# A graph attention layer: the attention logits, and the attention vectors folded into W, with stationary and moving operands swapped

## The chip, the core and the metric

The kernel runs on one core of a Trainium2 chip. The metric is the device time of one execution in microseconds (us). TensorE (PE in the profile) multiplies a stationary operand, brought in by a weight load (PEld), with a moving one that streams past it into PSUM. VectorE (DVE), ScalarE (ACT) and GpSimd (POOL) work on SBUF and PSUM; SyncE (SP) issues most DMAs here. Each engine has its own instruction stream, and semaphores tie them together.

## The reference

A graph with 3125 nodes of 1024 features and 50000 edges goes through a graph attention layer with 4 heads of 256 columns, then through a linear layer on block-quantised operands. Cut to what matters here:

```python
xn = layernorm(x)                                 # 3125 x 1024
xp = (xn @ W).reshape(N, 4, 256)
a_src = einsum('nhc,hc->nh', xp, att_src)         # the attention logits, 3125 x 4
a_dst = einsum('nhc,hc->nh', xp, att_dst)         # and 3125 x 4
e = leaky_relu(a_src[src] + a_dst[dst], 0.2)      # one per edge and self loop, per head
alpha = segment_softmax(e, dst)
x = x + relu(segment_sum(xp[src] * alpha, dst) + bias)
x = x + quantised_linear(layernorm(x), weight, bias)
```

The logits don't need xp: with the attention vectors folded into W, `wa = W @ [att_src | att_dst]` (1024 x 8), they are `xn @ wa` (3125 x 8).

## The kernel before, in words

The program is four stages, each a block of five instruction streams written out by hand (some parts as hardware loops), with a barrier between two blocks. The change lies in the first, `normalise`, from 0 to about 137 us of the span. No scheduler and no table sets the order: the work stands on each engine as the code has it.

W comes in eight chunks of 128 rows. For each, PE turns eight 128x128 blocks with transposes (`turn_w`, L699) into PSUM `tr_ps`, ACT copies them to `wT` (L644), and PE applies the attention columns (`apply_w`, L707): `att_cols` block of 128x8 as the weights, the turned block of 128x128 as the moving operand, eight products summed into 8 rows of `lg_ps`. So wa comes out lying on its side, as `waT`, 8 rows of 1024; ACT keeps each piece (`keep_wa`, L638). At the end eight small transposes (L719) turn `waT` upright into `small_ps`, and ACT copies that to `wa` (L651). PE then turns `largest` (L755), for which DVE waits (L505) before its turns over the tiles.

Then 25 tiles of 128 nodes. For a tile DVE makes the moments (L520 to L538), and a one-hot `hot_lo` (L486) of 17 columns of edge destinations for a histogram that rides along; ACT normalises (L618) and copies the turned tile from PSUM to `xnT` (L627), which SyncE also stores to DRAM; PE does, in one `turn`, the eight transposes of the next tile (L727), 17 matmuls of the histogram (`counts`, L740, bfloat16: `hot_lo` of 128x128 as weights, 32 columns moving), and the eight float32 matmuls of the logits (`logit`, L733): a block of `wa` of 128x8 as the weights, a block of `xnT` of 128x128 moving, into 8 rows of `lg_ps`. ACT keeps them in `logitsT` (L632). DVE may write the next `hot_lo` only when the histogram matmuls two tiles back are done (`lo_free`), and PE's logits of a tile wait for `xnT_ready`.

Behind the last tile stand a few small matmuls (L774 to L782), the last logits, and 25 small transposes (L787) that turn `logitsT` upright into `small_ps`; ACT copies them to `logits` (L677) and sends them to DRAM as `d_node` (L681). SyncE meanwhile stores the sources' low digits, `d_lo` (L416), and waits for the landing before the barrier (L257).

Of the kernel before, what the change touches and what calls it, by code (L numbers as in the profile page):

```python
# [18 lines left out]
ACT = mybir.ActivationFunctionType  # L19
AX = mybir.AxisListType  # L20

P = 128
N = 3125
D = 1024
E = 50000
HEADS = 4
C = D // HEADS
KC = D // P
TILES = -(-N // P)
# [214 lines left out]
def normalise(nc, maker, g):  # L244

    x, src, dst, W, att_src, att_dst = g["x"], g["src"], g["dst"], g["W"], g["att_src"], g["att_dst"]
    ident, logits = g["ident"], g["logits"]
# [9 lines left out]
    with ctx:  # L257
        sb, ps, sem = maker(ctx)
        att_row = sb("att_row", [2 * KC, P])

        att_cols = sb("att_cols", [P, KC, 2 * HEADS])
        waT = sb("waT", [2 * HEADS, D])
        logitsT = sb("logitsT", [2 * HEADS, TILES, P])
        wa = sb("wa", [P, KC, 2 * HEADS])
        digit = sb("digit", [P, HPAD], I32)

# [10 lines left out]
        wT = [room[:, (XS + j) * D:(XS + j + 1) * D] for j in range(2)]  # L277
        xnT = g["xnT"]
# [55 lines left out]
        wT_done = sem("wT_done")  # L334
        wT_kept = sem("wT_kept")
        wa_done = sem("wa_done")
        waT_kept = sem("waT_kept")
        wa_turned = sem("wa_turned")
        wa_kept = sem("wa_kept")
        logits_turned = sem("logits_turned")  # L340
        logits_kept = sem("logits_kept")
        hi_ready = sem("hi_ready")
        lo_ready = sem("lo_ready")
        lo_free = sem("lo_free")
# [263 lines left out]
        @block.scalar  # L608
        def _(act):
            def root(t, s):  # L610
                act.wait_ge(var_ready, t + 1)
                nc.scalar.activation(std[s][:, :], mv[s][:, 1:2], ACT.Sqrt).then_inc(std_ready, 1)

            def norm(t, j):
                act.wait_ge(rstd_ready, t + 1)

                act.wait_ge(tr_done, t + 1)
                nc.scalar.activation(xn[j % 2][:, :], xt[j][:, :], ACT.Identity, bias=shift[j % 2][:, :],  # L618
                                     scale=rstd[j % 2][:, :]).then_inc(xn_ready, 1)

            def tile(t, s, n):

                act.wait_ge(tr_done, t + 1 + SLOTS)
                act.wait_ge(lg_done, t + 1)
                if n is not None:
                    act.wait_ge(xnT_out[s], n)
                nc.scalar.activation(xnT[s][:, :, :].rearrange("p c n -> p (c n)"), tr_ps[s][:, :],  # L627
                                     ACT.Copy).then_inc(xnT_ready, 1)

            def keep(t, s):  # L630
                act.wait_ge(lg_done, t + 1 + SLOTS)
                nc.scalar.activation(logitsT[:, bass.ds(t, 1), :].rearrange("v o n -> v (o n)"), lg_ps[s][0:2 * HEADS, 0:P],  # L632
                                     ACT.Copy).then_inc(lg_kept, 1)


            def keep_wa(c):
                act.wait_ge(wa_done, c + 1)
                nc.scalar.activation(waT[:, c * P:(c + 1) * P], lg_ps[c % 2][0:2 * HEADS, 0:P], ACT.Copy).then_inc(waT_kept, 1)  # L638

            for c in range(KC):  # L640
                act.wait_ge(wT_done, c + 1)
                if c >= 2:
                    act.wait_ge(wa_done, c - 1)
                nc.scalar.activation(wT[c % 2][:, :], tr_ps[c % 2][:, :], ACT.Copy).then_inc(wT_kept, 1)  # L644
                if c >= 1:
                    keep_wa(c - 1)
                if c == KC // 2:
                    root(0, 0)
            keep_wa(KC - 1)
            act.wait_ge(wa_turned, 1)  # L650
            nc.scalar.activation(wa[:, :, :].rearrange("p c v -> p (c v)"), small_ps[:, 0:KC * 2 * HEADS], ACT.Copy).then_inc(wa_kept, 1)  # L651


            def turn(t, j, n, first=None):
                root(t + 1, (j + 1) % 2)
                norm(t, j)
                if first is None or first >= 1:
                    tile(t - 1, (j + 1) % 2, n)
                if first is None or first >= 2:
                    keep(t - 2, j % 2)  # L660

            for t in range(XS):
                turn(t, t, 16 if t == 3 else None, first=t)
            with act.Fori(1, TURNS) as i:
                for j in range(XS):

                    turn(XS * i + j, j, 16 * (2 * i + (j - 1) // 2))
            norm(TILES - 1, 0)
            tile(TILES - 2, 1, 16 * (TILES // 2 - 1))
            keep(TILES - 3, 0)  # L670
            tile(TILES - 1, 0, 16 * (TILES // 2))
            keep(TILES - 2, 1)
            keep(TILES - 1, 0)
            act.wait_ge(src_lo_turned, 1)
            nc.scalar.activation(lo_turned[:, :], hist_ps[:, :], ACT.Copy).then_inc(src_lo_kept, 1)
            act.wait_ge(logits_turned, 1)
            nc.scalar.activation(logits[:, :, :].rearrange("p t v -> p (t v)"), small_ps[:, 0:TILES * 2 * HEADS],  # L677
                                 ACT.Copy).then_inc(logits_kept, 1)

            act.wait_ge(logits_kept, 1)  # L680
            nc.scalar.dma_start(g["d_node"].rearrange("(t p) v -> p t v", p=P), logits[:, :, :]).then_inc(g["node_out"], 16)  # L681

        @block.tensor
        def _(pe):
# [16 lines left out]

            def apply_w(c):
                pe.wait_ge(wT_kept, c + 1)
                if c >= 2:
                    pe.wait_ge(waT_kept, c - 1)
                for n in range(KC):
                    last = nc.tensor.matmul(lg_ps[c % 2][0:2 * HEADS, 0:P], att_cols[:, n, :], wT[c % 2][:, n * P:(n + 1) * P],  # L707
                                            start=(n == 0), stop=(n == KC - 1))
                last.then_inc(wa_done, 1)

            turn_w(0)
# [1 line left out]
            for c in range(KC):  # L713
                if c + 1 < KC:
                    turn_w(c + 1)
                apply_w(c)
            pe.wait_ge(waT_kept, KC)
            for c in range(KC):
                last = nc.tensor.transpose(small_ps[:, c * 2 * HEADS:(c + 1) * 2 * HEADS], waT[:, c * P:(c + 1) * P],  # L719
                                           ident[0:2 * HEADS, 0:2 * HEADS])  # L720
            last.then_inc(wa_turned, 1)

            def tile(t, s):

                pe.wait_ge(xn_ready, t + 1 + XS)
# [4 lines left out]
            def logit(t, s):  # L730
                pe.wait_ge(xnT_ready, t + 1)
                for c in range(KC):
                    last = nc.tensor.matmul(lg_ps[s][0:2 * HEADS, 0:P], wa[:, c, :], xnT[s][:, c, :], start=(c == 0),  # L733
                                            stop=(c == KC - 1))
                last.then_inc(lg_done, 1)

# [44 lines left out]
            nc.tensor.matmul(tr_ps[1][:, 0:TILES], upper[:, :], count[:, :], start=True, stop=False)  # L781
            nc.tensor.matmul(tr_ps[1][:, 0:TILES], ones[:, :], cinc[:, :], start=False, stop=True).then_inc(cum_done, 1)  # L782
            logit(TILES - 1, 0)
            pe.wait_ge(w_powers, 1)
            pe.wait_ge(lg_kept, TILES)
            for t in range(TILES):
                last = nc.tensor.transpose(small_ps[:, t * 2 * HEADS:(t + 1) * 2 * HEADS], logitsT[:, t, :],  # L787
                                           ident[0:2 * HEADS, 0:2 * HEADS])
            last.then_inc(logits_turned, 1)


def project(nc, maker, g):
# [1293 lines left out]
```

## Time and profile before

| | |
|---|---|
| runs of the kernel | 1558.02 us median of 3 (1557.21 to 1558.68) |
| the profiled execution's own time | 1552.59 us |
| its span | 1550.8 us |
| busy in the span | PE 1382.0 us, PEld 960.2, DVE 1256.8, ACT 855.8, POOL 699.1 |
| granted share of TensorE's clock, mean | 0.965 |

How to read it: busy time of an engine is the union of its instructions; PEld is the weight loads, which lie beside PE's matmuls. The granted clock of a stretch is the share of 2.4 GHz that TensorE was given: 1.00 is 2.4 GHz, 0.50 is 1.2 GHz. A row of the timeline merges neighbouring instructions of one line; "x16" is how many, and its duration reaches from the first start to the last end. In the names the moving operand stands ahead of the weights: `lg_ps<-xnT,wa 128*8 128x128` has 128 rows by 8 columns as weights and 128x128 moving. A float32 matmul is two entries of a row, a 16-bit one or a transpose is one.

### The profile page before, as it was taken

The page shows a single profiled execution, that of the slowest core. Times are in us where ns is not written, and L with a number is a line of the kernel's source. Part 1 is how long each engine was busy: PE and PEld are TensorE (multiplying, and loading weights), DVE is VectorE, ACT ScalarE, POOL GpSimd, SP SyncE. Part 2 cuts the span into 40 slices and gives each one's busy share as a digit, 9 for nine tenths or more (in the row PEclk, how much of TensorE's full clock was granted, in tenths as well). Part 3 has the DMA queues.
Part 4 walks back from the last instruction along what each step waited for, and adds up shares of the span by engine and source line. Part 5 has one row for each costly group of instructions (what it writes and reads, how often), then busy time and mean ns, then how long its engine had stood idle before and what let it go on. Part 6 is the DMA issues. An engine that isn't in the chain of part 4 may idle for free. (4 is left out here: it accounts for less than half of the span.)

```text
span 1550.8 us, 36733 instructions
## 1 busy us (share of the span) xinstructions
PE 1382.0 (89%) x10949; PEld 960.2 (62%) x10949; DVE 1256.8 (81%) x2681; ACT 855.8 (55%) x2181; POOL 699.1 (45%) x630
## 2 busy tenths in 40 slices
PE   7997878888999867899999999999997099999997
PEld 5785444554444356788888888888886044444443
DVE  7887888888985277788888888888887899999990
ACT  3665111111234377788888888888885334434421
POOL 1002601000126078776776676767664244444441
PEclk9998999999999989999999999999999589999999
DMA  6774754442345278989898999999997546666633
GB/s 221 267 276 145 251 172 142 141 142 91 123 170 185 96 262 273 320 312 337 310 347 313 333 326 335 326 322 325 332 327 264 174 136 170 176 180 181 156 73 47
DMA packets 111652, 351.84 MB, mean 227 GB/s; under 512 B 24594, under 2 KB 24866, under 8 KB 111324
## 3 DMA queue, kind: packets, MB, share of 16 engines
q0 software_dynamic: 69504, 223.72, 43.8%
q1 hardware_dynamic: 38716, 126.30, 23.7%
q10 hardware_dynamic: 3360, 0.91, 0.2%
q8 instruction: 39, 0.64, 0.2%
q14 instruction: 33, 0.27, 0.1%
HBM read 307.14 MB, written 68.88 MB: 242 GB/s over the span
## 5 line engine op out<-in xcount | busy, mean ns | idle before, releaser
L1684 PE MATMUL sum_ps<-xg,wgt 128*128 128x256 f16 x5280 | 598.9, 273 | 55.6 <-ACT wgt L1656 27.5
L1656 ACT ACTIVATE wgt<-hot,tables 128x128 f16<-128x128 f16 x1760 | 544.1, 388 | 102.7 <-DVE hot L1595 63.7
L1684 PEld LDWEIGHTS sum_ps<-xg,wgt 128*128 128x128 f16 x5280 | 500.4, 98 | 117.8 <-issue 34.8
L1571 POOL DMA_INDIRECT xg<-d_xp,tables x432 | 431.0, 998 | 180.0 <-issue 139.1
L1466 PE MATMUL xp_ps<-w,xh 128*128 128x512 f16 x1200 | 283.2, 386 | 15.9 <-DMA gbias<-d_bias 8.7
L1637 DVE TENSOR_TENSOR acc<-sum_ps,acc 128x1024 f32 x220 | 269.4, 1225 | 0.0
L2053 PE MATMUL fmm_ps<-wdT,tables 128*128 128x512 f16 x1200 | 265.5, 381 | 0.0
L2053 PEld LDWEIGHTS fmm_ps<-wdT,tables 128*128 128x128 f16 x1200 | 115.9, 98 | 148.3 <-issue 13.8
L1466 PEld LDWEIGHTS xp_ps<-w,xh 128*128 128x128 f16 x1200 | 113.2, 99 | 144.0 <-issue 20.1
L1396 ACT ACTIVATE xp<-xp_ps,half_scale 128x1024 f16<-128x1024 f32 x25 | 27.9, 1114 | 295.4 <-PE xp_ps L1480 295.4
L1603 DVE TENSOR_TENSOR wgt<-hot,tables 128x512 f16<-128x512 f16 x440 | 171.0, 439 | 0.1
L1636 DVE TENSOR_TENSOR zsum<-z_ps,zsum 128x8 f32 x220 | 36.7, 167 | 121.0 <-PE z_ps L1694 120.9
L1800 POOL TENSOR_TENSOR tables<-tables,finv 128x1024 f32<-128x1024 f32 x25 | 68.3, 2732 | 74.1 <-DVE finv L1885 74.1
L1806 POOL TENSOR_TENSOR tables<-tables,fscale 128x1024 f32<-128x1024 f32 x25 | 47.8, 1914 | 117.6 <-DVE tables L1924 117.6
L1595 DVE TENSOR_SCALAR hot<-iota,tables 128x128 f16<-128x128 f16 x440 | 95.6, 305 | 0.4 <-DVE acc L1618 0.4
L1451 PEld LDWEIGHTS gat_ps<-table,oh 128*128 128x128 bf16 x1185 | 61.0, 100 | 52.3 <-issue 41.8
L1451 PE MATMUL gat_ps<-table,oh 128*128 128x100 bf16 x1185 | 67.3, 211 | 25.8 <-DVEq L1087 25.6
L1990 ACT ACTIVATE tables<-acc,fshift,frstd 128x1024 f32<-128x1024 f32 x25 | 31.0, 1241 | 107.2 <-DVE fshift L1927 105.0
L1010 POOL TENSOR_TENSOR w<-w,q_inv 128x1024 f32<-128x1024 f32 x8 | 15.3, 1914 | 126.1 <-DVE q_inv L1131 126.1
L1101 DVE SCALAR_TENSOR_TENSOR xp<-xp_ps,half_scale,xp 128x1024 f16<-128x1024 f32 x25 | 32.0, 1281 | 45.9 <-ACT xp_own L1397 44.2
L2037 PE MATMUL ftr_ps<-ident,tables 128*128 128x128 f32 x200 | 28.3, 288 | 45.2 <-POOL tables L1806 45.2
L1079 DVE TENSOR_TENSOR prod<-gat_ps,mask 128x500 f32<-128x500 f32 x79 | 53.2, 673 | 17.2 <-PE gat_ps L1451 11.5
(300 smaller groups left out, 1521.0 us busy)
## 6 DMA issues: line engine op xcount, KB each, us to landing
d_xnT<-xnT SPq DMA_DIRECT2D x25, 512.0 KB, 2.9
tables<-d_lo SPq DMA_DIRECT2D x40, 320.0 KB, 3.7
d_xp<-xp SPq DMA_DIRECT2D x25, 512.0 KB, 2.6
d_own<-xp_own SPq DMA_DIRECT2D x25, 512.0 KB, 4.0
own_row<-d_own SPq DMA_DIRECT2D x25, 512.0 KB, 4.1
wdT<-in_x_dram SPq DMA_DIRECT2D x24, 512.0 KB, 3.9
xnT<-d_xnT SPq DMA_DIRECT2D x24, 512.0 KB, 5.0
xr<-in_x_dram SPq DMA_DIRECT2D x24, 512.0 KB, 5.4
```

Source lines behind the costliest of these rows:

```text
L1079: return own.mark(nc.vector.tensor_tensor(out=prod[:, :, :, :], in0=gat_ps[u % 2][:, 0:UCOLS * V].rearrange("p (c h t) -> p c h t", c=UCOL ...
L1451: last = nc.tensor.matmul(gat_ps[u % 2][:, c * V:(c + 1) * V], oh[b % LB][:, col], table[a][:, :], start=(c == 0 and a == 0), stop=(c == U ...
L1466: nc.tensor.matmul(xp_ps[j][:, cols], xh[j][:, a, c, :], w16[:, c, b, cols], start=(c == 0 and a == 0 and b == 0), stop=False)
L1571: nc.gpsimd.indirect_dma_start(out=xg[s][u][:, :, :].rearrange("p a n -> p (a n)"), out_offset=None, in_=d_xp, in_offset=bass.IndirectOffs ...
L1595: nc.vector.tensor_scalar(hot[j][u][:, :], iota16[:, :], col(dstT, u, k), None, ALU.is_equal).then_inc(hot_ready, 1)
L1603: nc.vector.tensor_tensor(out=wgt[s][u][:, HEADS:V, :].rearrange("p v (n b) -> p v n b", b=2), in0=hot[j][u][:, :].rearrange("p (n b) -> p ...
L1637: nc.vector.tensor_tensor(out=s_acc, in0=sum_ps[j % SB][:, :], in1=s_acc, op=ALU.add).then_inc(added, 1)
L1656: last = nc.scalar.activation(wgt[j % WB][u][:, h, :], hot[j % TURN][u][:, :], ACT.Copy, scale=col(numT[:, h, :], u, k))
L1684: last = nc.tensor.matmul(sum_ps[s][:, h * C:(h + 1) * C], w[u][:, a * HEADS + h, :], x[u][:, b, h * C:(h + 1) * C], start=(u == 0 and h % ...
L1800: nc.gpsimd.tensor_tensor(out=blocks(xn[t % XN]), in0=blocks(xn[t % XN]), in1=spread(inv[t % 2][:, :]), op=ALU.mult).then_inc(y_ready, 1)
L1806: nc.gpsimd.tensor_tensor(out=blocks(xn[t % XN]), in0=blocks(xn[t % XN]), in1=spread(scale[t % XN][:, :]), op=ALU.mult).then_inc(xq_ready, 1)
L2053: last = nc.tensor.matmul(mm_ps[j][:, cols], xqT[j][:, a, c, :], wdT[:, c, b, cols], start=False, stop=(c == KC - 1 and a == 1))
```

## The change

In `apply_w` and in `logit` the two operands change places. The turned 128x128 block (`wT`, `xnT`) is now the stationary operand, and the eight attention columns (`att_cols`, `wa`) move. The result stands upright at once: 128 rows of 8. `apply_w` writes its eight columns per chunk straight to `small_ps`, all eight chunks in one accumulation group, and ACT copies the whole to `wa` once. `waT`, `keep_wa` and the eight transposes go. ACT's `keep` writes a tile's 128x8 logits straight to `logits`; `logitsT`, the 25 transposes and the last copy go, and the DMA of `d_node` waits for the last `keep`.

```diff
@@ scalar
             def keep(t, s):
                 act.wait_ge(lg_done, t + 1 + SLOTS)
-                nc.scalar.activation(logitsT[:, bass.ds(t, 1), :].rearrange("v o n -> v (o n)"), lg_ps[s][0:2 * HEADS, 0:P],
+                nc.scalar.activation(logits[:, bass.ds(t, 1), :].rearrange("p o v -> p (o v)"), lg_ps[s][:, 0:2 * HEADS],
                                      ACT.Copy).then_inc(lg_kept, 1)
-            def keep_wa(c):
-                act.wait_ge(wa_done, c + 1)
-                nc.scalar.activation(waT[:, c * P:(c + 1) * P], lg_ps[c % 2][0:2 * HEADS, 0:P], ACT.Copy).then_inc(waT_kept, 1)
...
-                if c >= 1:
-                    keep_wa(c - 1)
...
-            keep_wa(KC - 1)
-            act.wait_ge(wa_turned, 1)
+            act.wait_ge(wa_done, KC)
             nc.scalar.activation(wa[:, :, :].rearrange("p c v -> p (c v)"), small_ps[:, 0:KC * 2 * HEADS], ACT.Copy).then_inc(wa_kept, 1)
...
-            act.wait_ge(logits_turned, 1)
-            nc.scalar.activation(logits[:, :, :].rearrange("p t v -> p (t v)"), small_ps[:, 0:TILES * 2 * HEADS],
-                                 ACT.Copy).then_inc(logits_kept, 1)
-
-            act.wait_ge(logits_kept, 1)
+            act.wait_ge(lg_kept, TILES)
             nc.scalar.dma_start(g["d_node"].rearrange("(t p) v -> p t v", p=P), logits[:, :, :]).then_inc(g["node_out"], 16)
@@ tensor
             def apply_w(c):
                 pe.wait_ge(wT_kept, c + 1)
-                if c >= 2:
-                    pe.wait_ge(waT_kept, c - 1)
                 for n in range(KC):
-                    last = nc.tensor.matmul(lg_ps[c % 2][0:2 * HEADS, 0:P], att_cols[:, n, :], wT[c % 2][:, n * P:(n + 1) * P],
-                                            start=(n == 0), stop=(n == KC - 1))
+                    last = nc.tensor.matmul(small_ps[:, c * 2 * HEADS:(c + 1) * 2 * HEADS], wT[c % 2][:, n * P:(n + 1) * P],
+                                            att_cols[:, n, :], start=(c == 0 and n == 0), stop=(c == KC - 1 and n == KC - 1),
+                                            skip_group_check=True)
                 last.then_inc(wa_done, 1)
...
-            pe.wait_ge(waT_kept, KC)
-            for c in range(KC):
-                last = nc.tensor.transpose(small_ps[:, c * 2 * HEADS:(c + 1) * 2 * HEADS], waT[:, c * P:(c + 1) * P],
-                                           ident[0:2 * HEADS, 0:2 * HEADS])
-            last.then_inc(wa_turned, 1)
-
...
             def logit(t, s):
                 pe.wait_ge(xnT_ready, t + 1)
                 for c in range(KC):
-                    last = nc.tensor.matmul(lg_ps[s][0:2 * HEADS, 0:P], wa[:, c, :], xnT[s][:, c, :], start=(c == 0),
+                    last = nc.tensor.matmul(lg_ps[s][:, 0:2 * HEADS], xnT[s][:, c, :], wa[:, c, :], start=(c == 0),
                                             stop=(c == KC - 1))
                 last.then_inc(lg_done, 1)
...
-            pe.wait_ge(w_powers, 1)
-            pe.wait_ge(lg_kept, TILES)
-            for t in range(TILES):
-                last = nc.tensor.transpose(small_ps[:, t * 2 * HEADS:(t + 1) * 2 * HEADS], logitsT[:, t, :],
-                                           ident[0:2 * HEADS, 0:2 * HEADS])
-            last.then_inc(logits_turned, 1)
```

PE's stream at the end of the turns, before the change (the last two turns, the small matmuls, the last tile's logits; here a shape is that of the output):

```order
L727 MATMUL tr_ps<-ident,tables 128x128 x8
L740 MATMUL hist_ps<-hot_hi,hot_lo 128x32 x17
L733 MATMUL lg_ps<-xnT,wa 8x128 x8
L774 MATMUL tr_ps<-tf,ones 128x196
L778 MATMUL hist_ps<-ident,src_lo 128x128 x4
L781 MATMUL tr_ps<-count,upper 128x25
L782 MATMUL tr_ps<-cinc,ones 128x25
L733 MATMUL lg_ps<-xnT,wa 8x128 x8
L787 MATMUL small_ps<-ident,logitsT 128x8 x25
L257 UNCONDITIONAL_BRANCH
```

The same place after it:

```order
L702 MATMUL tr_ps<-ident,tables 128x128 x8
L715 MATMUL hist_ps<-hot_hi,hot_lo 128x32 x17
L708 MATMUL lg_ps<-wa,xnT 128x8 x8
L749 MATMUL tr_ps<-tf,ones 128x196
L753 MATMUL hist_ps<-ident,src_lo 128x128 x4
L756 MATMUL tr_ps<-count,upper 128x25
L757 MATMUL tr_ps<-cinc,ones 128x25
L708 MATMUL lg_ps<-wa,xnT 128x8 x8
L257 UNCONDITIONAL_BRANCH
```

The order within a turn is the same, the operands of the logits (L733, now L708) are swapped, and the 25 transposes at the end are gone.

ACT's stream in the W part, before:

```order
L644 ACTIVATE wdT<-tr_ps 128x1024 x2
L638 ACTIVATE waT<-lg_ps 8x128
L644 ACTIVATE wdT<-tr_ps 128x1024
L638 ACTIVATE waT<-lg_ps 8x128
L644 ACTIVATE wdT<-tr_ps 128x1024
...
L644 ACTIVATE wdT<-tr_ps 128x1024
L638 ACTIVATE waT<-lg_ps 8x128 x2
L651 ACTIVATE wa<-small_ps 128x64
```

and after:

```order
L633 ACTIVATE wdT<-tr_ps 128x1024 x5
L606 ACT_TABLE_LOAD
L606 ACTIVATE std<-mv 128x1
L633 ACTIVATE wdT<-tr_ps 128x1024 x3
L637 ACTIVATE wa<-small_ps 128x64
```

The copies of the turned W (`wT`, which lies in the room of `wdT`) are left alone, the eight small copies between them are gone.

## Rows read from the trace of the kernel before

**Rows 1.** the page's 40 slices: the TensorE clock that was granted, in tenths.

```profile
PEclk9998999999999989999999999999999589999999
```

**Rows 2.** busy us (instructions) by stretch, PEclk, DMA share, GB/s.

```profile
9.40:33.20 23.80, 21.58 (x184) 16.48 (x182) 18.86 (x21) 10.53 (x18) 0.00 (x0) 1.00 0.69 261
...
36.70:40.20 3.50, 2.48 (x10) 2.07 (x10) 3.40 (x12) 1.37 (x3) 0.00 (x0) 0.50 0.43 150
...
43.50:132.00 88.50, 88.50 (x970) 72.24 (x969) 77.66 (x247) 57.13 (x92) 0.00 (x0) 1.00 0.74 258
132.00:135.60 3.60, 3.15 (x39) 2.63 (x37) 3.18 (x15) 0.74 (x2) 0.00 (x0) 1.00 0.10 22
135.70:149.20 13.50, 4.89 (x12) 1.75 (x13) 9.09 (x16) 10.63 (x11) 6.78 (x7) 0.50 0.83 206
```

**Rows 3.** a turn in order of time: start us, us, engine, line.

```profile
84.23 1.91 PE L733 MATMUL lg_ps<-xnT,wa 128*8 128x128 f32 x16
...
86.08 1.09 PE L727 MATMUL tr_ps<-ident,tables 128*128 128x128 f32 x8
...
86.90 1.10 PEld L740 LDWEIGHTS hist_ps<-hot_hi,hot_lo 128*128 128x128 bf16 x17
...
88.02 1.91 PE L733 MATMUL lg_ps<-xnT,wa 128*8 128x128 f32 x16
```

**Rows 4.** the timeline, DVE's first two one-hots.

```profile
35.42 1.29 DVE L486 TENSOR_TENSOR hot_lo<-dlo,iota_b 128x2176 bf16<-128x2176 bf16 x1
...
38.90 1.29 DVE L486 TENSOR_TENSOR hot_lo<-dlo,iota_b 128x2176 bf16<-128x2176 bf16 x1
```

**Rows 5.** the timeline of the W part, PE.

```profile
5.32 3.67 PE L699 MATMUL tr_ps<-ident,w 128*128 128x128 f32 x16 [2.18 <-DMA w<-in_L_gnn_W_dram]
...
11.99 1.91 PE L707 MATMUL lg_ps<-wdT,att_cols 128*8 128x128 f32 x16
...
27.31 3.66 PE L707 MATMUL lg_ps<-wdT,att_cols 128*8 128x128 f32 x32
...
32.30 0.27 PE L755 MATMUL small_ps<-ident,largest 128*2 128x128 f32 x1 [0.31 <-ACT wa L651]
```

**Rows 6.** groups by line: busy us, mean ns of one, idle before.

```profile
L733 PE MATMUL lg_ps<-xnT,wa 128*8 128x128 f32 x400 | 48.2, 274 | 0.0
```

**Rows 7.** the timeline behind the last turn, weight loads.

```profile
131.04 0.30 PEld L781 LDWEIGHTS tr_ps<-count,upper 128*128 128x128 f32 x2
...
131.26 0.30 PEld L782 LDWEIGHTS tr_ps<-cinc,ones 128*128 128x128 f32 x2
...
133.93 1.61 PEld L787 LDWEIGHTS small_ps<-ident,logitsT 8*128 8x128 f32 x25 [0.71 <-issue]
```

**Rows 8.** durations ns, min/median/max, of two lines' weight loads.

```profile
L781 PEld LDWEIGHTS tr_ps<-count,upper x2: 190/191/192, 131.0 to 131.2; 128*128 128x128 f32 x2
...
L758 PEld LDWEIGHTS small_ps<-most_row,ones x2: 283/308/333, 38.6 to 38.8; 2*128 2x128 f32 x2
```

**Rows 9.** busy by stretch, columns as in rows 2, in the next stage.

```profile
354.20:357.50 3.30, 1.39 (x9) 0.42 (x5) 3.27 (x5) 0.00 (x0) 0.00 (x0) 1.00 0.38 148
```

**Rows 10.** the timeline at half clock, ahead of the turns.

```profile
40.28 1.57 PEld L727 LDWEIGHTS tr_ps<-ident,tables 128*128 128x128 f32 x8 [1.14 <-issue]
...
41.20 1.06 PE L727 MATMUL tr_ps<-ident,tables 128*128 128x128 f32 x4
...
41.84 0.77 PEld L740 LDWEIGHTS hist_ps<-hot_hi,hot_lo 128*128 128x128 bf16 x17
```

**Rows 11.** the timeline, end of the turns and of the stage.

```profile
128.29 1.91 PE L733 MATMUL lg_ps<-xnT,wa 128*8 128x128 f32 x16
...
136.04 0.40 ACTq L681 DMA_DIRECT2D d_node<-logits  x1
...
136.87 0.34 SPq L942 DMA_DIRECT2D tables<-d_lo  x1
```

More of the change, by code:

```diff
@@ L261, in normalise @@
         att_cols = sb("att_cols", [P, KC, 2 * HEADS])
-        waT = sb("waT", [2 * HEADS, D])
-        logitsT = sb("logitsT", [2 * HEADS, TILES, P])
         wa = sb("wa", [P, KC, 2 * HEADS])
@@ L336, in normalise @@
         wa_done = sem("wa_done")
-        waT_kept = sem("waT_kept")
-        wa_turned = sem("wa_turned")
         wa_kept = sem("wa_kept")
-        logits_turned = sem("logits_turned")
-        logits_kept = sem("logits_kept")
         hi_ready = sem("hi_ready")
```

## The prediction

> **What bounds the kernel now.** I read the page's slices first, where the change lies in the first four of 40: TensorE (PE) is granted nine tenths or more of its clock in three of them and eight in the fourth [rows 1]: the clock is mostly there to be lost. Then busy time by stretch, to see which engine is full. The turns over the node tiles, 43.5 to 132 us, show PE busy 88.50 of 88.50 us, DVE 77.66, at the full clock (2.4 GHz); 36.7 to 40.2, just ahead, stands at granted clock 0.50 (1.2 GHz) [rows 2]. Then one turn in order of time [rows 3]: logit matmuls from 84.23, transposes from 86.08, histogram matmuls from 86.90, the next logits at 88.02. A turn is 88.02 - 84.23 = 3.79 us: 1.85 for logits, 0.82 for transposes, 1.12 for the histogram. DVE's own turn, where nothing holds it up yet, is 38.90 - 35.42 = 3.48 us [rows 4]; so PE sets the pace, and at most 0.3 us a turn can be won before DVE does.
>
> Before the turns, W is turned and applied in eight chunks: the second one's products begin at 11.99, the seventh's at 27.31, (27.31 - 11.99)/5 = 3.06 us apart, and the last end at 27.31 + 3.66 = 30.97. A small chain over ScalarE (ACT) follows, to the matmul at 32.30 that releases DVE [rows 5].
>
> **The price of one pass.** A float32 matmul stands as two passes in the rows: the 200 logit matmuls are 400 pairs of a weight load and a matmul [rows 6]. Today a pass loads 8 columns and moves 128: 16 passes in 1.91 us, of which the last takes 0.273, so (1.91 - 0.27)/15 = 0.109 us [rows 3, 6]. After the change it loads 128 columns and moves 8. Just this kind of load stands in the tail: L781 and L782, 128x128 float32 as weights, 25 columns moving. Their loads start at 131.04 and 131.26, two loads each, so 0.11 us a pass, and the matmuls hide behind the next load [rows 7]. The pass therefore changes its limit (from moving to loading) and keeps its price: 16 x 0.11 = 1.76 against 1.74 us. The swap as such wins nothing on PE. Bounds: from 0.0615 a pass ((1.61 - 0.14)/24 from L787, whose 25 transposes load 8x128) to 0.13 (load and an unhidden matmul of 8 columns); I take 0.11, because L781 loads as many float32 columns in the same two passes.
>
> The Trainium skill speaks against the hope in this swap (TensorE: Matmul & The Clock Gate, LDWEIGHTS, and Fast Weight Load): a load's time goes with its columns, about P/1.2 ns, which is 107 ns at 128, and the fast load is not given to float32. The trace agrees, 0.11 us a load [rows 7]. By either the logits of a turn take 1.7 to 1.8 us.
>
> **What it does to the clock.** The streaming half of a pass shrinks from 128 columns to 8, 16 times a turn, while the weight loads stay dense. Two places in the trace tell what that may do. From 132.0 to 135.6 PE was busy 3.15 of 3.60 us and its weight loads 2.63; the first part were logit passes, the rest the 25 transposes of L787, which load 128 columns and move 8. The clock then stood at 0.50 for the next 13.5 us [rows 2, 7]. In front of the turns it is much the same: products until 30.97, one 128-column matmul at 32.30, and half clock at 36.7 [rows 2, 5]. Against them, the stretch 354.2 to 357.5 had PE busy only 1.39 us, weight loads 0.42, but with 512 columns a matmul, and had clock 1.00 [rows 9]. So in the one place where loads were dense and the moving side narrow, the loads did not hold the clock. A turn moves 16 x 128 columns for the logits now and 16 x 8 after, beside 8 x 128 of the transposes and 17 x 32 of the histogram, which stay. I forecast that the clock falls in the W part and stays at 1.2 GHz through the turns. Nothing brings it back within them: at half clock, 36.7 to 40.2 had PE busy 2.48 of 3.50 us, with 8 transposes of 128 columns, and full speed did not come; it came 3.3 us later, after a turn with the logits' wide streams too [rows 2].
>
> The same page (section on the clock gate) tells of a monitor of how busy PE has been; by PE's busy time alone, which the loads would keep high, the clock would stay up. That is the second case below. Its section on PE-mode transposes has it that transposes don't count as busy in the same way; here they do, since from 5.32 to 8.99 us PE did transposes alone, 3.67 us of them, and 9.4 to 33.2 is granted 1.00 [rows 2, 5]. If full-speed transposes did not count either, the turn would keep still less, and the forecast would stand the same.
>
> **The sum, at half clock.** Four transposes took 1.06 us there, the last 0.42 of it, so (1.06 - 0.42)/3 = 0.213 each, about twice the 0.109 of a full-speed pass, and 8 make 1.71 [rows 10]. A float32 load of 128 columns at half clock stands once: L758, median 308 ns against the 191 of L781 [rows 8]. That is 0.117 more a load, so a pass of 0.11 + 0.117 = 0.227 at most; a doubling, as with the transposes, gives 0.22. I take 0.213 a pass, the stream's own figure, 3.41 for 16. The histogram's 17 loads took 0.77 unrolled at half clock [rows 10]; inside the loop, where a register operation stands ahead of each matmul, 1.10 at full clock [rows 3]. I take 0.90 between the two, since a longer turn leaves time to work more of these operations ahead. With 0.10 after the logits: 3.41 + 0.10 + 1.71 + 0.90 = 6.12, and I take 6.15 a turn. Low bound 6.0 (histogram 0.77), high bound 6.6 (3.63 for the logits and 1.12).
>
> The first of 24 turns starts with the transposes at 40.28, and the last one's logits end at 128.29 + 1.91 = 130.20 [rows 10, 11]: 89.9 us. After: 24 x 6.15 = 147.6, so +57.7.
>
> W part: the second chunk's products would start at 12.0 as now, seven are left, and five groups of transposes. 7 x 3.41 + 5 x 1.71 + gaps of 0.25 six times = 23.9 + 8.6 + 1.5 = 34.0; less 0.7, as I let the clock fall only in the course of the first. The end is at 45.3 against 30.97: +14.4 (10 if it falls later; W has landed by then and isn't waited for). From the chain behind it go 8 transposes and an ACT copy: 32.30 - 30.97 = 1.33 becomes about 0.5 (one copy and two hand-overs), so -0.8 [rows 5]. DVE waits behind L755 as before, and its first turn only shifts.
>
> Tail: the logits of tile 24 at half clock 3.5 instead of 1.91, the four small groups ahead +1.3: +2.9. The 25 transposes, from 133.93 on [rows 7], and the copy behind them go: the logits' DMA, now issued at 136.04, could be issued near 133.9. But the next stage begins at 136.87 [rows 11] only when SyncE has seen the store of `d_lo` landed too, which the change doesn't move; of 2.1 us (the most that can show) I take 0.2. ACT loses eight small copies in the W part and keeps one for each tile, of 128x8 instead of 8x128; that is hidden, with ACT busy 57.13 of 88.50 us in the turns [rows 2].
>
> Sum: 57.7 + 14.4 - 0.8 + 2.9 - 0.2 = +74.0 us. The profiled execution took 1552.6 (span 1550.8), the median of the runs is 1558.0; on the first it makes 1626.6, on the second **1632**. Everything behind 136.87 stays, 74 us later.
>
> **The rivals.**
> - *Half clock in a part of the turns only.* Transposes and histogram matmuls stand side by side and may bring full speed back now and then. With between three and seven tenths of the loss: +22 to +52, 1580 to 1610. For it: at half clock they make 2.6 us on end. Against: the stretch of 36.7 to 40.2 had 8 transposes and did not get it [rows 2].
> - *Clock stays, no change.* If weight loads of all 128 rows hold the clock (L787's loads have 8 rows, which leaves this open), a turn stays 3.79 +- 0.05, W part -0.8, tail -0.2: -1.0, 1557 (1555 to 1559).
> - *Faster, the other side.* If a load of 128 float32 columns goes at L787's 0.0615 and the clock stays, the logits cost 0.98, PE's turn falls to 3.0 and DVE's 3.48 decides: -0.3 x 24 = -7.2; W part 16 x 0.048 = -0.77 a chunk, of which I let waits for W's arrival leave -4; chain -0.8: -12, 1546. It gains as soon as a pass costs less than 0.109, and from 0.09 down DVE decides. Against it stand L781 and L782 with twice the price.
>
> **Chances.** Half clock throughout 0.72, in part 0.12, clock kept 0.10, faster 0.06. The likeliest case alone: 1621 to 1648 (turn 6.0 to 6.6, which is -4 to +11, and the W part -4 to +2, with 3 us for what the sum leaves out). With the partial case the range is 1580 to 1648. What can be told from no change is 0.2%, 3 us: slower 0.84 (the first two), same 0.10, faster 0.06.
>
> **What the changed profile would show.** Right: granted clock 0.50 from about 13 us on to the start of the next stage; a turn of 6.1 to 6.2 us with logit loads of 128 columns at 0.213 us each as the longest part; DVE waiting over 2 us a turn for the histogram. Wrong: PEclk 1.00 in the turns (then the clock step failed); loads at 0.06 us with DVE unwaited (the price of the load); or a gain at the end beyond 0.2 us (the tail).

## The result

The changed kernel takes 1620.36 us, median of 8 runs (1617.41 to 1624.56), the kernel before 1557.62 beside it (8 runs). The ratio is 1.0406, 95% interval 1.0392 to 1.0420: slower by 4.1%, 62.7 us. The profiled executions stand 68.4 us apart (1552.59 against 1621.04; spans 1550.8 and 1619.2).

From the page of the changed kernel, the granted clock in 40 slices and the logits' matmuls (busy us, mean ns of one | idle before):

```profile
PEclk6555589999999997999999999999999679999999
...
L708 PE MATMUL lg_ps<-wa,xnT 128*128 128x8 f32 x400 | 89.0, 361 | 0.0
```

Slices are 40.5 us now. The first stands at six tenths and the next four at five, where there were nine and eight [rows 1]. The 400 logit passes have PE busy 89.0 us where it was 48.2 [rows 6]. Busy time by stretch (columns as in rows 2):

```profile
9.40:12.60 3.20, 3.20 (x31) 3.20 (x31) 3.17 (x2) 1.45 (x2) 0.00 (x0) 1.00 0.99 352
12.80:33.20 20.40, 20.40 (x99) 20.40 (x99) 15.01 (x17) 5.69 (x7) 0.00 (x0) 0.50 0.65 245
...
51.00:186.90 135.90, 135.82 (x985) 134.33 (x985) 80.18 (x254) 59.37 (x93) 0.00 (x0) 0.50 0.49 172
```

The clock falls 12.7 us into the span (12.8 to 33.2 has PE busy 20.40 of 20.40 us), and the turns, 51.0 to 186.9, have PE busy 135.82 of 135.90 us at granted clock 0.50, its weight loads 134.33. That PE was never idle did not keep the clock. In the same place of the kernel before, PE was busy less (21.58 of 23.80 us, 9.4 to 33.2 [rows 2]) and kept it. One turn in order of time, against [rows 3]:

```profile
121.13 3.49 PEld L708 LDWEIGHTS lg_ps<-wa,xnT 128*128 128x128 f32 x16
...
124.36 1.76 PEld L702 LDWEIGHTS tr_ps<-ident,tables 128*128 128x128 f32 x8
...
126.10 0.76 PEld L715 LDWEIGHTS hist_ps<-hot_hi,hot_lo 128*128 128x128 bf16 x17
...
126.79 3.49 PEld L708 LDWEIGHTS lg_ps<-wa,xnT 128*128 128x128 f32 x16
127.13 1.29 DVE L480 TENSOR_TENSOR hot_lo<-dlo,iota_b 128x2176 bf16<-128x2176 bf16 x1 [2.19 <-PE hist_ps L715]
```

A turn is 126.79 - 121.13 = 5.66 us against 3.79, from the start of one group of loads to the next: 3.23 for the logits (1.85 before), 1.74 for the transposes (0.82), 0.69 for the histogram (1.12). DVE waits 2.19 us a turn for the histogram; before, it was nearly the equal of PE. The W part, against [rows 5]:

```profile
20.78 3.42 PE L687 MATMUL small_ps<-att_cols,wdT 128*128 128x8 f32 x16
...
25.79 3.42 PE L687 MATMUL small_ps<-att_cols,wdT 128*128 128x8 f32 x16
...
35.82 6.83 PE L687 MATMUL small_ps<-att_cols,wdT 128*128 128x8 f32 x32
...
42.97 0.37 PE L730 MATMUL small_ps<-ident,largest 128*2 128x128 f32 x1 [0.31 <-ACT wa L637]
```

A chunk takes 25.79 - 20.78 = 5.01 us, the products end at 35.82 + 6.83 = 42.65 instead of 30.97. And what no term of the forecast had, the start of the second stage (issues of SyncE, ACT and GpSimd, and PE's first product there), against [rows 11]:

```profile
193.21 0.40 ACTq L663 DMA_DIRECT2D d_node<-logits  x1
...
193.69 0.37 SPq L410 DMA_DIRECT2D d_lo<-lo_turned  x1
...
197.05 0.81 SPq L911 DMA_DIRECT2D tables<-d_lo  x2
...
198.81 1.60 POOL L960 DMA_INDIRECT d_head<-logits,start_i  x1 [0.30 <-issue]
...
199.13 0.30 SPq L925 DMA_DIRECT2D gbias<-d_bias  x1
...
210.68 2.72 PE L1435 MATMUL xp_ps<-w,xh 128*128 128x512 f16 x6 [17.71 <-DMA gbias<-d_bias]
```

PE's first product of the second stage comes 210.68 - 197.05 = 13.6 us behind its start. In the kernel before, the same row reads so:

```profile
144.31 5.21 PE L1466 MATMUL xp_ps<-w,xh 128*128 128x512 f16 x12 [8.67 <-DMA gbias<-d_bias]
```

That is 144.31 - 136.87 = 7.4 us behind its start, and both wait for `gbias`, the bias that SyncE loads from DRAM.

So the 68.4 us of the two profiled executions go to five places: the start of the turns comes 10.8 us later (40.28 to 51.08), 24 turns take 135.8 us instead of 89.9 (+45.9), the small matmuls and the last logits 6.1 instead of 3.3 (+2.7), the way from the last logit to the next stage 4.1 instead of 3.4 (+0.7), and from there to PE's first product 13.6 instead of 7.4 (+6.2). That is 66.3; the remaining 2.1 stand in the third stage, which the change doesn't touch.

### The profile page after: what moved, and what is told of

Its sections match the earlier page's. It is cut to its first block and busy times, and to the rows that moved or that the text cites. A ratio compares the mean times of both kernels' runs of the same rounds, so it can differ in the third digit from the quotient of the medians.

```text
span 1619.2 us, 36651 instructions
## 1 busy us (share of the span) xinstructions
PE 1445.6 (89%) x10916; PEld 1042.2 (64%) x10916; DVE 1256.5 (78%) x2681; ACT 853.9 (53%) x2172; POOL 700.1 (43%) x630
## 5 line engine op out<-in xcount | busy, mean ns | idle before, releaser
L708 PE MATMUL lg_ps<-wa,xnT 128*128 128x8 f32 x400 | 89.0, 361 | 0.0
L708 PEld LDWEIGHTS lg_ps<-wa,xnT 128*128 128x128 f32 x400 | 87.3, 330 | 0.0
```

Source lines behind the costliest of these rows:

```text
L708: last = nc.tensor.matmul(lg_ps[s][:, 0:2 * HEADS], xnT[s][:, c, :], wa[:, c, :], start=(c == 0), stop=(c == KC - 1))
```

## The experiments

Two theories at first. The clock theory is the forecast's: passes that move eight columns lose the full clock, dense weight loads don't hold it. The load theory: a float32 load of 128 columns is dear in itself, some 0.2 us at any clock, and the low clock only stands beside it. Later a third point is tested: where the late start of the second stage comes from. One thing holds for every kernel here, the one before included: PE waits 4.17 us for ScalarE ahead of the turns, and they begin at 1.2 GHz. So what differs in the turns is whether the clock comes back.

### Shares: the logits alone, the W part alone

`logits_only` has the kernel before in the W part (L636 to L651, L702 to L721) and the changed `keep`, `logit` and end; `w_only` is the reverse.

```diff
 # logits_only, against before
-                    last = nc.tensor.matmul(lg_ps[s][0:2 * HEADS, 0:P], wa[:, c, :], xnT[s][:, c, :], ...
+                    last = nc.tensor.matmul(lg_ps[s][:, 0:2 * HEADS], xnT[s][:, c, :], wa[:, c, :], ...
 # w_only, against before
-                    last = nc.tensor.matmul(lg_ps[c % 2][0:2 * HEADS, 0:P], att_cols[:, n, :], wT[c % 2][:, n * P:(n + 1) * P], ...
+                    last = nc.tensor.matmul(small_ps[:, c * 2 * HEADS:(c + 1) * 2 * HEADS], wT[c % 2][:, n * P:(n + 1) * P], att_cols[:, n, :], ...
```

> The W part as before the change, the logits (and the end of the stage) as after it. By the clock theory (few moving columns lose the full clock, the weight loads do not hold it): W part ends at 31 us as before, the turns stand at half clock at the 5.65 us the changed kernel shows, so about 24 x 1.9 = 46 us more, with the later start of the next stage (6 to 7 us) some 52 to 58 us over the kernel before. By the load theory (a float32 load of 128 columns beside eight moving ones is itself dear, about 0.2 us, at any clock): the same time, so this run tells shares, not causes.

> The W part as after the change, the turns and the end of the stage as before it. Clock theory: the W part ends near 42.7 us at half clock (+11), the wide logits of the first turn bring the full clock back and the turns stand at 3.79 us; some 11 us over the kernel before. If instead a lost clock stayed lost once the turns begin, the turns would be longer and the loss above 40 us. Load theory: also +11, with nothing lost in the turns.

`logits_only` took 1607.92 us, ratio 1.0337 (1.0320 to 1.0355), +51.5; `w_only` 1568.30, ratio 1.0077 (1.0058 to 1.0095), +11.9. Together 63.4, the whole change 62.7: the two parts add up. (The 11.9 is the middle of two kinds of execution, 1566.1 and 1566.2 us beside 1570.4 and 1570.6; below, where the late start is weighed, this comes back.) Busy time by stretch of `logits_only`:

```profile
9.40:32.60 23.20, 21.07 (x180) 16.07 (x177) 18.08 (x19) 10.10 (x18) 0.00 (x0) 1.00 0.69 264
40.00:175.60 135.60, 135.60 (x984) 134.09 (x984) 79.95 (x254) 58.74 (x93) 0.00 (x0) 0.50 0.50 172
```

Full clock in its W part, half in its turns. In the profile of `w_only` the clock's column reads 1.00 from the start, though 16 passes of its W part take 3.27 us from start to start, as in the changed kernel; so there the durations have to be read. Its first two turns (loads), and the turns behind them by stretch:

```profile
56.30 2.75 PEld L715 LDWEIGHTS lg_ps<-xnT,wa 128*8 128x8 f32 x16
59.26 0.86 PEld L709 LDWEIGHTS tr_ps<-ident,tables 128*128 128x128 f32 x8 [0.22 <-issue]
...
58.70:145.50 86.80, 86.72 (x950) 70.64 (x948) 75.41 (x241) 55.98 (x89) 0.00 (x0) 1.00 0.73 253
```

The transposes' loads take 0.86 us from the second turn on, as at full clock, where the first turn's took 1.57. Wide logits behind a W part at half pace bring the full clock back and keep it. A lost clock is therefore not lost for good; in the turns with narrow passes it never came back.

### The decisive pair: wide loads with wide streams, narrow loads with narrow streams

`wide128` is `logits_only` with each pass moving 128 columns, the eight read 16 times over; `wide64` and `wide32` the same with 64 and 32. `narrow` is the kernel before with the stream cut to 8 columns; it leaves out the logits of 120 of the 128 nodes of a tile.

```diff
 # wide128 (r = 16), wide64 (8), wide32 (4), against logits_only
-                    last = nc.tensor.matmul(lg_ps[s][:, 0:2 * HEADS], xnT[s][:, c, :], wa[:, c, :], ...
+                    many = wa[:, c, :].unsqueeze(1).to_broadcast([P, 16, 2 * HEADS])
+                    last = nc.tensor.matmul(lg_ps[s][:, 0:16 * 2 * HEADS].rearrange("p (r v) -> p r v", r=16), xnT[s][:, c, :], many, ...
 # narrow, against before (keep copies 8x8; logitsT is zeroed once)
-                    last = nc.tensor.matmul(lg_ps[s][0:2 * HEADS, 0:P], wa[:, c, :], xnT[s][:, c, :], ...
+                    last = nc.tensor.matmul(lg_ps[s][0:2 * HEADS, 0:2 * HEADS], wa[:, c, :], xnT[s][:, c, 0:2 * HEADS], ...
```

> As logits_only, but the eight columns of wa are read 16 times over, so that each pass loads 128 columns and moves 128 (the output is 128 wide, of which 8 are kept). Clock theory: the granted clock is 1.00 in the turns, a pass costs 0.11 to 0.117 us, a turn 3.8 to 3.95 us; the time is that of the kernel before plus 0 to 9 us (the last for the later start of the next stage). Load theory: more work per pass, the turn stays at 5.6 us or longer, 50 us and more over the kernel before.

> The kernel before, but each logit matmul moves only 8 of its 128 columns (so the logits of 120 nodes of every tile are left out); weights stay 8 columns wide, so neither loads nor streams are long. Clock theory: the turns fall to half clock although no load is wide, and at half clock the passes are cheap: turn 3.5 to 3.7 us, bounded by DVE or by the transposes and the histogram (1.74 + 0.7 + 16 x 0.06). Time within 10 us of the kernel before. Load theory: the clock stays at 1.00 and the turn is DVE's 3.48 us, 7 us faster than before.

`wide128` took 1561.57 us, ratio 1.0034 (1.0022 to 1.0047): with sixteen times the streamed columns, the same loads and the same results kept, 46 us less than `logits_only`. Its turns by stretch, and one turn:

```profile
46.30:131.20 84.90, 84.88 (x944) 80.24 (x942) 74.09 (x233) 53.38 (x89) 0.00 (x0) 1.00 0.73 254
...
85.39 1.87 PEld L727 LDWEIGHTS lg_ps<-wa,xnT 128*128 128x128 f32 x16
...
87.18 0.91 PEld L720 LDWEIGHTS tr_ps<-ident,tables 128*128 128x128 f32 x8
...
88.84 1.87 PEld L727 LDWEIGHTS lg_ps<-wa,xnT 128*128 128x128 f32 x16
```

16 loads of 128 float32 columns from 85.39 to 87.18, 1.79 us or 0.112 us a pass, near the price that the forecast read off L781 [rows 7, 8]. (The turn in view is 88.84 - 85.39 = 3.45 us; the odd and even turns of the loop differ, and 24 of them take 131.26 - 40.11 = 91.15 us, 3.80 each.) The load theory falls with this run. In itself 0.112 is only an upper bound for the load, as a stream of 128 columns takes 0.109 a pass too. The load alone, beside eight moving columns at full clock, stands in the W part of the changed kernel, in an execution whose clock fell later (the profile of `late_node_2`, below; granted 1.00 from 8.7 to 14.9 us):

```profile
10.91 1.86 PEld L688 LDWEIGHTS small_ps<-att_cols,wdT 128*128 128x128 f32 x16
12.62 0.94 PEld L682 LDWEIGHTS tr_ps<-ident,w 128*128 128x128 f32 x8
```

That is (12.62 - 10.91)/16 = 0.107 us. `narrow` shows the other side, no wide load anywhere in the logits:

```profile
33.30:128.80 95.50, 76.46 (x994) 70.37 (x994) 85.06 (x265) 57.45 (x97) 0.00 (x0) 0.50 0.71 244
...
84.43 0.45 PEld L734 LDWEIGHTS lg_ps<-xnT,wa 128*8 128x8 f32 x16
...
85.65 1.57 PEld L728 LDWEIGHTS tr_ps<-ident,tables 128*128 128x128 f32 x8 [0.77 <-ACT tables L619]
...
88.19 0.45 PEld L734 LDWEIGHTS lg_ps<-xnT,wa 128*8 128x8 f32 x16
```

Granted clock 0.50 for 95.5 us, with narrow loads and narrow streams. (PE was busy 76.46 of 95.50 us there, as it waits for ScalarE's tile in every turn, so by itself this run doesn't tell narrow streams from a PE that is less busy; `logits_only` and `wide128`, both busy without a break, do.) It took 1555.19 us, ratio 0.9994 (0.9983 to 1.0005): no difference, since the loads of 16 narrow passes take 0.45 us and the whole turn 88.19 - 84.43 = 3.76 us even at 1.2 GHz, a little over the 3.5 to 3.7 expected. So the lost clock has a price only where the work at half speed is longer than the turn. The wide loads at half clock make it long: the damage has two halves, the narrow stream with which the clock is lost and the wide load that pays for it.

> logits_only with the eight columns read 8 times over: a pass loads 128 columns and moves 64. Clock theory: a turn then moves 16 x 64 + 8 x 128 + 17 x 32 columns, nearer to the kernel before than to the change; I expect granted clock 1.00 and a turn of 3.8 us. If it were the load alone that costs, the turn would be 5.6 us.

> The same with 32 columns moving. The place where the clock is lost lies somewhere between 8 and 128: I expect this one to be granted full speed in a part of the turns only, with a time between wide128 and logits_only. The load theory expects 5.6 us a turn here too.

One time each: `wide64` 1561.03 us against 1556.04 for the kernel before, `wide32` 1609.28. By stretch, three of `wide64`, then the turns of `wide32`:

```profile
49.10:72.90 23.80, 23.78 (x260) 22.41 (x260) 21.06 (x62) 14.33 (x24) 0.00 (x0) 1.00 0.75 256
73.00:79.70 6.70, 6.70 (x48) 6.64 (x47) 4.94 (x19) 3.69 (x7) 0.00 (x0) 0.50 0.78 273
79.80:133.50 53.70, 53.68 (x609) 50.74 (x607) 47.07 (x152) 33.18 (x55) 0.00 (x0) 1.00 0.68 239
...
40.00:175.80 135.80, 135.77 (x984) 134.26 (x984) 80.12 (x254) 58.73 (x93) 0.00 (x0) 0.50 0.50 172
```

At 64 columns the clock came back and was then lost for 6.7 us of the turns, at 32 for all of them. I had expected 32 to lie between, in clock and in time; that was wrong, it cost the whole (+53.2 us), and 64 nearly nothing beyond what `wide128` loses. For 64 I had expected the full clock throughout, and it was not quite. Neither width is a rule: both hold for these turns, with their transposes and their histogram.

### The late start of the second stage

`wide128` still lost 5.1 us, though its turns stand at 3.80. Issues and PE's first product of its second stage:

```profile
134.85 0.40 ACTq L674 DMA_DIRECT2D d_node<-logits  x1
135.34 0.37 SPq L413 DMA_DIRECT2D d_lo<-lo_turned  x1
138.68 0.81 SPq L930 DMA_DIRECT2D tables<-d_lo  x2
...
151.91 1.44 PE L1454 MATMUL xp_ps<-w,xh 128*128 128x512 f16 x3 [17.30 <-DMA gbias<-d_bias]
```

151.91 - 138.68 = 13.2 us, as in the changed kernel. What the two share, and the kernel before doesn't, is the early send of `d_node` (L681 before): the 25 transposes are gone, so ACT issues it ahead of SyncE's `d_lo` and not 1.7 us behind it. The landing of `d_lo`, which the barrier waits for, of the changed kernel and then of the kernel before (KB each, median us to landing):

```profile
d_lo<-lo_turned SPq DMA_DIRECT2D x1, 128.0 KB, 2.9
...
d_lo<-lo_turned SPq DMA_DIRECT2D x1, 128.0 KB, 1.9
```

And GpSimd, which waits for `d_node`, starts its scatters (`d_head<-logits`) 1.8 us into the changed kernel's stage, before SyncE has issued `gbias`; in the kernel before only 5.8 us in. Two kernels hold the send back:

```diff
 # late_node against after, wide128_late against wide128
             act.wait_ge(lg_kept, TILES)
+            act.wait_ge(stored_small, 32)
             nc.scalar.dma_start(g["d_node"].rearrange("(t p) v -> p t v", p=P), logits[:, :, :]).then_inc(g["node_out"], 16)
```

> The changed kernel, but ScalarE sends the logits to DRAM (d_node) only after SyncE's stores, d_lo among them, have landed. Collision theory (the logits' 3200 small rows, sent ahead of d_lo, delay its landing and the barrier, and GpSimd's scatters, which wait for d_node, start ahead of the load of gbias and delay it): the stage ends 0.7 us sooner behind the last logits, PE's first product comes some 7.5 us behind the barrier instead of 13.6; together 6 to 7 us less than the changed kernel, about 1614. The rival (the late start of the next stage comes from the half clock, or from nothing that d_node does): no difference.

> wide128 (swapped logits at full clock, W part of the kernel before) with the send of d_node held until SyncE's stores have landed. There the clock does not wander, so the collision shows alone: by the collision theory the barrier comes 0.5 to 0.7 us sooner and PE's first product 6 us sooner behind it, so the ratio to the kernel before falls from wide128's 1.0034 to 0.999 (+- 0.0015). By the rival (d_node's place costs nothing that lasts) it stays at 1.003.

> The same kernel as late_node, once more with more rounds, since the 6.9 us that its profile showed at the stage's end stood against 1 to 3 us in its times. Collision theory: ratio to the kernel before 1.0360 to 1.0375 against the change's 1.0406. Rival: 1.040 again, and the gain is then given back later.

`wide128_late` took 1554.42 us, ratio 0.9991 (0.9980 to 1.0003), against 1.0034 (1.0022 to 1.0047): the intervals don't touch. Its stage boundary:

```profile
136.03 0.40 ACTq L675 DMA_DIRECT2D d_node<-logits  x1
136.85 0.81 SPq L931 DMA_DIRECT2D tables<-d_lo  x2
...
142.68 1.08 POOL L980 DMA_INDIRECT d_head<-logits,start_i  x1 [0.31 <-issue]
...
143.99 5.28 PE L1455 MATMUL xp_ps<-w,xh 128*128 128x512 f16 x12 [10.72 <-DMA gbias<-d_bias]
```

PE starts 143.99 - 136.85 = 7.1 us into the stage, again as in the kernel before. On the changed kernel itself the same edit shows in the profile:

```profile
199.34 0.81 SPq L912 DMA_DIRECT2D tables<-d_lo  x2
...
206.54 5.28 PE L1436 MATMUL xp_ps<-w,xh 128*128 128x512 f16 x12 [10.79 <-DMA gbias<-d_bias]
```

7.2 us instead of 13.6. (The late send puts two things right at once: `d_lo` lands in 2.0 us again, and the scatters start behind the bias load. That the scatters are what holds the bias back is read from the order of the issues; no run moves them alone.)

The times resolve little of that at first sight: 1617.61 us and, again, 1618.15, ratio 1.0399 both times (1.0380 to 1.0417, 1.0379 to 1.0419), against 1.0406 (1.0392 to 1.0420). The expected 1614 us, and then 1.0360 to 1.0375, were missed. The reason lies in the W part: its products end at 42.65 us in the profile of the change, at 45.44 and 41.32 in the two of `late_node`, the same code each time. In the first of these the pace is that of the half clock from the first products on, 16 passes in 11.59 - 8.32 = 3.27 us:

```profile
8.32 3.53 PEld L688 LDWEIGHTS small_ps<-att_cols,wdT 128*128 128x128 f32 x16
11.59 1.76 PEld L682 LDWEIGHTS tr_ps<-ident,w 128*128 128x128 f32 x8
```

In the second the clock fell at about 15.0 us, in the change at 12.7. So there are two kinds of execution: in some the full clock is never reached in the W part, in others it is reached and lost. The recorded mean of the granted clock tells them apart: the profiles with 0.974 (`late_node`) and 0.968 (`w_only`) are of the first kind, with the column at 1.00 although the passes go at half pace, those with 0.907 (the change) and 0.910 of the second. Sorted by it, each time less the median of the kernel before that ran beside it:

| mean of the record | the change | `late_node`, both times |
|---|---|---|
| 0.91, clock reached and lost | +59.8 to +63.6, median +62.5 (6 runs) | +56.1 to +60.2, median +58.0 (3) |
| 0.97, clock never reached | +65.7 and +66.9 (2) | +59.8 to +63.8, median +62.9 (6) |

Within either kind the late send is worth some 3 to 5 us; it was hidden because six of its nine runs, and only two of the change's eight, never reached the full clock. This sorting was done afterwards and on few runs, so it is an estimate. That the send causes the late start is shown by the profiles and by `wide128_late`.

### A kernel that beats both

Two readings of the kernel before gave edits that have nothing to do with the swap. PE's histogram group takes 1.10 us in the loop [rows 3], where the trace has one register operation of 55 ns ahead of each of its matmuls (340 in 20 turns); and PE waits for `gbias` at the start of the second stage.

```diff
 # unrolled, against before
-            with pe.Fori(1, TILES // 2 - 1) as i:
+            for i in range(1, TILES // 2 - 1):
 # gbias_first, against before: this line moves ahead of SyncE's first load_digits
+            sp.dma_start(bias3[:, :], d_bias[0:1, :, :].rearrange("o a n -> (o a) n")).then_inc(bias3_in, 16)
             for b in range(LB):
                 load_digits(b)
```

> The kernel before, with one line moved: SyncE loads the GNN bias (gbias) as the first DMA of the second stage instead of the fifth. PE waits for it until 144.3 us today; the table it also needs is ready at 141.8. If that wait is the one that ends last, PE starts about 2.3 us sooner and the kernel is 1 to 2.5 us faster (0.1%); if x or W's halves end last there, or the lead is lost before the barrier, no difference.

> The kernel before with PE's twenty turns in the hardware loop written out (the other engines keep their loops), so that no register operation stands ahead of the histogram matmuls. If these operations set the histogram's 1.12 us a turn, the group falls to the 0.62 of the turns outside the loop, PE's turn to 3.3 us, and DVE's 3.48 decides: 20 x 0.30 = 6 us faster, ratio 0.996. If PE's array itself is the bound at 3.79, no difference.

> Both edits on the kernel before: turns written out on PE and the bias load ahead. If they add up, 6 + 1.5 us faster, ratio 0.995; this would beat both kernels.

`gbias_first` took 1554.50 us, ratio 0.9982 (0.9971 to 0.9993), `unrolled` 1549.01, ratio 0.9957 (0.9942 to 0.9972), both together 1547.36, ratio 0.9946 (0.9928 to 0.9964): 9 us faster than the kernel before, a small gain, but clear of the noise. Two turns of `unrolled`, PE's loads and DVE:

```profile
84.16 0.58 PEld L740 LDWEIGHTS hist_ps<-hot_hi,hot_lo 128*128 128x128 bf16 x17
...
84.78 1.62 PEld L733 LDWEIGHTS lg_ps<-xnT,wa 128*8 128x8 f32 x16
...
85.44 1.29 DVE L486 TENSOR_TENSOR hot_lo<-dlo,iota_b 128x2176 bf16<-128x2176 bf16 x1
...
88.28 1.62 PEld L733 LDWEIGHTS lg_ps<-xnT,wa 128*8 128x8 f32 x16
...
88.90 1.29 DVE L486 TENSOR_TENSOR hot_lo<-dlo,iota_b 128x2176 bf16<-128x2176 bf16 x1
```

The histogram's 17 loads take 0.58 us, PE's turn is 88.28 - 84.78 = 3.50, DVE's 88.90 - 85.44 = 3.46 with no wait ahead of it: DVE sets the pace, at the 3.48 of [rows 4]. In `gbias_first` the wait that ends last is another:

```profile
143.47 5.46 PE L1466 MATMUL xp_ps<-w,xh 128*128 128x512 f16 x12 [6.37 <-DVE table L1049]
```

PE starts 5.1 us into the stage (138.32) instead of 7.4, now released by DVE's tables.

## Why the prediction was right, and where its terms were off

The forecast was 1632 us (1580 to 1648), slower with 0.84, and half clock through W part and turns as the likeliest cause. The time is 1620.36 us, and the cause is shown by `logits_only` and `wide128` together, with `narrow` beside them. The size is less good than it looks: the band given for half clock throughout alone was 1621 to 1648, and 1620.36 lies just under it; the range holds only because it also took in the partial case, which did not come.

- *The price of a pass.* 0.11 us forecast for a load of 128 float32 columns at full clock, 0.107 measured (`late_node_2`). The swap as such gains next to nothing, as forecast: 16 passes and 8 transposes take 13.52 - 10.91 = 2.61 us there, and 1.85 + 0.82 = 2.67 in a turn of the kernel before.
- *The clock.* It fell at 12.7 us (forecast: about 13; that the moment fits is luck, since the same code lost it at 15.0 us in one profile and never reached it in another), stayed at 0.50 to the end of the stage and did not come back within the turns. What carried this step was the stretch 132.0 to 135.6 [rows 2], where PE was busy 3.15 of 3.60 us with dense loads and lost it all the same, as its last matmul ended. The case of a clock kept by loads of 128 rows, which those rows left open, is out.
- *The turn.* Here the sum was too high: 6.15 against 5.66 us, 24 x 0.49 = 12 us, and 5.66 lies under the low bound of 6.0 too. The histogram took 0.69 instead of the 0.90 that I had put between 0.77 and 1.12, so it is under the lower bound too. I take it that at the longer turn the register operations were done ahead; no run shows that by itself. The logits took 3.23 instead of 3.41 + 0.10: the gap of 0.10 that stood behind them at full clock is not there when the loads are the long part, and a pass comes to 0.202, not 0.213. The transposes were right, 1.74 against 1.71.
- *The W part.* +10.8 us at the start of the turns against 14.4 - 0.8 = 13.6. A chunk takes 5.01 us, not 5.37: a cheaper pass, and no gap of 0.25. The small chain behind it shrank from 1.33 to 0.32 us (forecast 0.5). From execution to execution this part moves by up to 4 us (41.32 to 45.44).
- *The last matmuls.* +2.7 against +2.9.
- *The tail.* This step failed. I let the early logits count for 0.2 us and wrote that everything behind the stage stays as it is. The early send of `d_node` made the stage's end 0.7 us later and PE's start in the next one 6.2 us later in the profile: in sending earlier it met `d_lo`, and in landing earlier it let GpSimd's scatters run ahead of the bias load. The rule I had not followed there is to ask what an earlier transfer releases and whom it meets.
- *The sum.* +74.0 forecast, +68.4 between the profiled executions, +62.7 between the medians. Errors of both signs met: turns and W part 15 us too dear, the tail 7 us too cheap; 2.1 us more came in the third stage. That the sum ends only 6 us from the profiles owes something to these errors cancelling. The last 5.7 us, from 68.4 to 62.7, lie in the executions profiled: that of the kernel before was 5 us under its median.
- *The rivals.* Half clock in a part of the turns did not come, at 8 columns nor at 32; it showed for 6.7 us at 64.

The Trainium skill (TensorE: Matmul & The Clock Gate, its section on the clock gate) tells of a monitor that watches how busy PE is. In the turns of the changed kernel PE was busy 135.82 of 135.90 us at 1.2 GHz, so for this kernel the rule doesn't hold with the busy time of a profile, in which a matmul that moves eight columns stands at 361 ns; the measurement decides.

## What to carry to other kernels

Choose the stationary operand of a small product not by its instruction count alone: in these runs a pass cost about the longer of load and stream (0.107 us where the load set it, 0.109 where the stream did), and it was the width of the stream that decided whether the full clock was granted. Before a change makes streams narrow, work out the turn at half clock too, with the wide loads nearly doubled; if it fits beside the other engines (as in `narrow`) the loss is free, if not it is the whole price. And where a transfer is sent earlier, look at what waits for it: its early landing can start work that delays another transfer on the path.

## What the runs showed of the hardware

- PE busy without a break is no sign of a full clock: 135.9 us at 100% busy were granted 0.50, and the same loads with 128 columns moving were granted 1.00 (`wide128`), though what they added was thrown away.
- A float32 load of 128 columns beside eight moving ones cost 0.107 us a pass at 2.4 GHz (`late_node_2`) and 0.202 at 1.2 GHz (the change), start to start, not fully twice.
- The record of the clock can miss what happened: in two profiles it reads 1.00 over passes that take 0.20 us each. Elsewhere here the two agree, and the durations of known passes tell.
- A register operation ahead of a bfloat16 matmul in a hardware loop took longer than the matmul: 55 ns, where 17 histogram passes took 1.10 us in the loop and 0.58, or 34 ns each, written out.
- The landing of a store of 128 KB went from 1.9 to 2.9 us when 3200 rows of 32 bytes had been sent 0.5 us ahead of it by another engine, and back to 2.0 when they were held (`wide128_late`).
